# The mixtures of 14 experts: three of TensorE's counts folded into one, and the turned chunks moved two pairs of tiles earlier

### What is the reference?

```python
x = h.reshape(N, 128)                               # h is the layernorm of x
probs = softmax(x @ gate_w.T)                       # 14 experts
top2_p, top2_i = top_k(probs, 2)
w = top2_p / max(top2_p.sum(-1), 1e-10)
hh = gelu(einsum('nd,edf->nef', x, w1) + b1)        # d = 128, f = 256
all_out = einsum('nef,efd->ned', hh, w2) + b2
moe = w[:, 0:1] * all_out[n, top2_i[:, 0]] + w[:, 1:2] * all_out[n, top2_i[:, 1]]
result = clip(x + moe, -100, 100)                   # and then x + 0.5 * result
```

### What does the change do?

The transposes of a chunk, and the first products, no longer count on semaphores of their own, but for the first two of each. Who waited for them now waits for a count of the second products (`s_dn`) that comes later in PE's order: for the first product of pair k, the second product of pair k - 2, which PE does right behind it; for a chunk turned at pair k, the second product of pair k. A chunk is turned five pairs ahead of its first use in PE's loop, not three (at pair 0 at the earliest), and ACT copies it after the Gelu of the pair behind the one at which it is turned.

```diff
-    TURN = {HEADS[c] // 2 - 3: c for c in range(2, len(HEADS))}
+    TURN = {max(HEADS[c] // 2 - 5, 0): c for c in range(2, len(HEADS))}
+    TURNED = {c: k + 1 for k, c in TURN.items()}
+    assert len(TURN) == len(HEADS) - 2
...
+        def turning(c):
+
+            return (s_tr, c + 1) if c < 2 else (s_dn, TURNED[c])
+
+        def upped(k):
+
+            return (s_up, k + 1) if k < AHEAD else (s_dn, k - AHEAD + 1)
+
...
                     if b:
-                        sp.wait_ge(s_tr, c - NC + 1)
+                        sp.wait_ge(*turning(c - NC))
...
                         mm = pe.transpose(PS[:, c % 2, j * P:(j + 1) * P], xg[:, k, j, :], IDN[:, :])
-                    mm.then_inc(s_tr, 1)
+                    if c < 2:
+                        mm.then_inc(s_tr, 1)
...
-                    mm.then_inc(s_up, 1)
+                    if k < AHEAD:
+                        mm.then_inc(s_up, 1)
...
                 def turned(c):
-                    act.wait_ge(s_tr, c + 1)
+                    act.wait_ge(*turning(c))
                     if c >= 2:
-                        act.wait_ge(s_up, HEADS[c - 1] // 2)
+                        act.wait_ge(*upped(HEADS[c - 1] // 2 - 1))
...
                 for k in range(PAIRS):
-                    act.wait_ge(s_up, k + 1)
-                    if k >= UB:
-                        act.wait_ge(s_dn, k - UB + 1)
+                    act.wait_ge(*upped(k))
...
                     routing(k)
-                    if k in TURN:
-                        turned(TURN[k])
+                    if k - 1 in TURN:
+                        turned(TURN[k - 1])
```

### Where does the old version spend its time?

How to read it: one execution, slowest core, us unless ns; L and a number is a source line. 1 busy time by engine, 2 the same in 40 slices (tenths; PEclk the granted TensorE clock), 3 DMA queues, 4 the chain that set the end, 5 groups by cost and what they waited for, 6 DMA issues and landing times. The chain is left out here.

```text
span 3985.4 us, 60421 instructions
## 1 busy us (share of the span) xinstructions
PE 3596.6 (90%) x20845; PEld 1571.1 (39%) x20845; DVE 3108.4 (78%) x7157; ACT 2039.5 (51%) x3136; POOL 1267.7 (32%) x1378
## 2 busy tenths in 40 slices
PE   5999999988888869999999898776999999999976
PEld 2222222254444441222222444663444444444476
DVE  7899999747756679999999378666677777777666
ACT  2577777841144524777777512442444444444454
POOL 1010011001123110011011013463666667677655
PEclk9799999999999987999999999887999999999998
DMA  4211211230020023211211500342000000000034
GB/s 110 68 52 51 58 52 51 83 101 0 20 60 1 1 62 82 58 52 51 58 52 44 159 0 13 99 133 75 2 2 2 2 2 11 4 5 9 2 110 135
DMA packets 330713, 192.86 MB, mean 48 GB/s; under 512 B 172194, under 2 KB 285626, under 8 KB 330410
## 3 DMA queue, kind: packets, MB, share of 16 engines
q1 hardware_dynamic: 314634, 155.93, 14.7%
q0 software_dynamic: 14048, 32.79, 2.9%
q10 hardware_dynamic: 1728, 0.28, 0.0%
HBM read 119.74 MB, written 67.90 MB: 47 GB/s over the span
## 5 line engine op out<-in xcount | busy, mean ns | idle before, releaser
L877 DVE TENSOR_REDUCE ra_mh<-PS 128x1 f32<-128x512 f32 x2048 | 1309.5, 685 | 59.8 <-PE PS L737 39.7
L819 ACT ACTIVATE ra_p<-PS 128x1024 f32<-128x1024 f32 x1024 | 992.0, 1018 | 314.3 <-PE PS L745 313.9
L754 PE MATMUL PS<-ra_p,ra_va 128*32 128x512 f32 x4096 | 569.1, 608 | 0.3
L745 PE MATMUL PS<-ra_q,ra_k 75*128 75x512 bf16 x2048 | 539.8, 384 | 3.9 <-ACT ra_p L819 1.5
L2717 ACT ACTIVATE ca_p<-PS 128x1024 f32<-128x1024 f32 (+3 forms) x384 | 304.9, 810 | 368.7 <-PE PS L2610 360.6
L2788 POOL TENSOR_TENSOR ca_s<-ca_s,ca_p 128x1024 f32<-128x1024 f32 (+3 forms) x256 | 414.0, 1617 | 65.2 <-ACT ca_p L2717 44.5
L737 PE MATMUL PS<-ra_k,ra_q 48*128 48x512 bf16 x1024 | 409.7, 401 | 17.0 <-DMA ra_qo<-q_parts 16.4
L737 PE MATMUL PS<-ra_ko,ra_qo 48*128 48x512 bf16 x1024 | 410.5, 401 | 9.2 <-DVE ra_mh L877 9.2
L737 PEld LDWEIGHTS PS<-ra_k,ra_q 48*128 48x128 bf16 x1024 | 95.0, 93 | 663.6 <-DVE ra_mh L877 373.3
L2606 PE MATMUL PS<-ca_q,ca_k 64*128 64x512 f32 (+3 forms) x1536 | 318.8, 495 | 0.0
L2627 PE MATMUL PS<-ca_p,ca_v 128*64 128x512 f32 (+3 forms) x1536 | 290.3, 498 | 1.6 <-POOL ca_p L2777 1.5
(11 more groups left out here) (270 smaller groups left out, 5541.1 us busy)
## 6 DMA issues: line engine op xcount, KB each, us to landing
ra_k<-k_parts SPq DMA_DIRECT2D x128, 144.0 KB
ra_q<-q_parts SPq DMA_DIRECT2D x128, 144.0 KB
ao_ot<-o_heads SPq DMA_DIRECT2D x16, 1024.0 KB, 8.6
o_heads<-rp_rot POOLq DMA_DIRECT2D x122, 128.0 KB, 3.6
f_xg<-expert_tokens SPq DMA_DIRECT2D x56, 256.0 KB, 4.2
expert_outputs<-f_yb SPq DMA_DIRECT2D x56, 256.0 KB, 2.3
expert_tokens<-X SPq DMA_DIRECT2D x28, 256.0 KB, 3.7
q_parts<-rp_parts SPq DMA_DIRECT2D x48, 128.0 KB, 2.4
```

Source lines behind the costliest of these rows:

```text
L745: mm = pe.matmul(PS[:, j, :], K[0:KROWS, ub, j, (step % KT) * P:(step % KT + 1) * P], Q[0:KROWS, ub, j, (step // KT) * BT:(step // KT + 1) ...
L754: mm = pe.matmul(PS[VW * j:VW * (j + 1), 4, :], VA[:, ub, step % KT, j, :], PR[:, s % 2, j, :], start=(s % KT == 0), stop=(s % KT == KT - ...
L819: act.activation(PR[:, s % 2, PH * pair:PH * (pair + 1), :], PS[:, PH * pair:PH * (pair + 1), :], ACT.Exp, scale=float(DH) ** -0.5).then_i ...
L877: dve.tensor_reduce(mh[:, pair, KT * odd + t, h:h + 1], PS[:, 5 + number % 3, :], AX.X, ALU.max).then_inc(s_bank[number % 3], 1)
```

### What were the times without the change?

| | |
|---|---|
| time, median of 3 runs | 3981.51 us (3978.48 to 3984.64) |
| the profiled execution's own time | 3988.04 us |
| its span in the profile | 3985.4 us |
| mean granted TensorE clock | 0.957 |
| PE / DVE / ACT / POOL busy, whole span | 90% / 78% / 51% / 32% |
| first mixture of 14: first product's first and last start in it | 2518.6 us; the stage ends near 2665 us |
| second mixture of 14 | from near 3806 us; the last first product starts at 3949.8 us |

### Did it help?

About level: a run takes 0.19% more time than it did.

The changed kernel is slower: 3992.55 us median of 28 runs (3986.48 to 4001.61) against 3985.98 us of the kernel before (3978.48 to 3990.44, 28 runs). The ratio is 1.0019, 95% interval 1.0013 to 1.0025, which is 7.6 us (5 to 10) on 3986 us; the two medians themselves lie 6.6 us apart. The kernel before stood at 3981.51 us by its first 3 runs and stands at 3985.98 us by 28, so 4.5 us of the distance to any time that was forecast from the first figure is no work of the change. The profiled execution took 3990.16 us, span 3988.4 us, mean granted clock 0.958.

A forecast was written before the change was run, and what follows sets the result against it. The prediction took PE to set the pace where the change acts. Its terms, -4 us for ACT's waits, +2 us for later Gelus and +4 us for late loads, summed to +2 us: 3983.5 us, predicted as 3983 us, range 3974 to 3991.

The forecast's parts named there:

- 4 us gained: PE's waits that ACT ends (2.2, 1.5, 0.6 us in the first mixture): half counted as gained, 2 us a mixture, 4 in both.
- Gelus that start later: Gelu released 0.9 us later, showing only at ACT's table reloads and the pipeline's drain: 1 us a mixture, 2 in both.
- late loads: First chunk of each next sequence, loaded behind a store, lands late: 0.7 us at three boundaries a mixture, 4 in both.
- slow rival: First two chunks at each boundary land 1 us or more late, unhidden: 12 us in both mixtures, 3992 us; slower: 0.18.
- the transposes' own time only moves: Transposes turned earlier in PE's loop: their own time only moves, so the sum holds no term for it.
- the signals that TensorE no longer sends: Counts that PE signals beside its matmuls, removed by the change: they take no visible time.

### Why was the prediction wrong?

The forecast was 3983 us (3974 to 3991), practically no change, from 3981.5 us: 4 us gained, 2 us lost by Gelus that start later, 4 us lost by late loads. Measured were 3992.55 us, which is 7.6 us more than the kernel before (ratio 1.0019, 1.0013 to 1.0025).

The miss of 9 us in the time has two parts. 4.5 us of it is the starting point: the kernel before takes 3985.98 us by 28 runs and not the 3981.5 us of the first three. The other 4.6 us are steps of the forecast (+2 us forecast, +6.6 us between the medians). That the ratio still lies within 0.2%, to which I gave 0.70, is by a hair and partly luck, since the gain behind it did not come. Luck is also that my slow rival named 3992 us: it wanted two late chunks at each of six changes of sequence, 12 us, and only two waits, 1.0 and 1.4 us, cost time.

**The main cause.** The change gains nothing for TensorE, which sets the pace, and it delays it in three ways: by chunks that its transposes ask for before they are loaded, by Gelus that a later count holds back, and at places where transposes were hidden and are not now. In some executions a fall of the clock comes on top. Counted pair by pair in one trace of each kernel, as the start of every pair's second product from the start of its mixture's loop, both loops of 60 pairs together lose 9.2 us. The first two parts were taken away by runs of their own; the other two are read from the traces:

- Late loads, 2.3 us. With the loads issued one store earlier the loss in pairs 38 to 42 fell from 3.0 to 0.7 us, of which late loads give 0.2 to 0.4 us back later; the whole kernel's ratio went from 1.0019 to 1.0013, which its interval (1.0004 to 1.0023) does not tell apart. The same edit on the kernel before changed nothing there (0.02 us).
- Gelus held back, 2.4 us. With the first products' own count put back, the loss of pairs 10 to 16 fell from 1.8 to 0.1 us and that of the last pair from 0.8 us to nothing. The ratio was 1.0007 (0.9998 to 1.0017). The larger part, 1.7 us, is one copy per mixture: ACT (ScalarE) stands at the copy of the second sequence's first chunk, which the later count releases 0.9 us later than the own count would, and the next Gelu stands behind it. With the loads early and the copies of the sequences' first chunks moved behind that Gelu, the 1.8 us were gone too.
- The half clock, 1.6 us in an execution that has it. In the second mixture the granted clock fell to 0.50 after an idle time of 2.01 us; two of the five traced kernels with chunks turned five pairs ahead showed it, the changed kernel among them.
- Earlier transposes, about 1 us at the start of the two loops, and more later on. With the loads earlier and the count back, 3.8 us of loss stayed. 1.6 us of it is the fallen clock, 0.4 us a half clock that lasted longer at the start, about 1 us what the start loses in all five kernels, and 0.4 us the pairs 38 to 42 of the second mixture; the remaining 0.4 us are small steps. In the changed kernel the longer half clock at the start made 0.7 us.

**The gain of 4 us did not come: this step failed.** I had taken half of TensorE's waits that ACT ends, 2 us a mixture, as saved when ACT no longer stands at turned chunks. With late loads and held Gelus both taken away, those waits did fall, from 7.5 to 4.2 us over both mixtures, but TensorE's waits for VectorE's weight copies rose from 21.4 to 26.4 us. The kernel before has nine waits that ACT ends. With late loads and held Gelus taken away, none of the nine is shorter (three are the same to 0.01 us, six longer by 0.2 to 0.3 us), and seven of them are ended by VectorE's weights. The longest, before and then in that run (first products are L2189 and L2200, the copy of weights L2323), and that run's waits in the first mixture, where the kernel before has 11.6 us for weights:

```profile
3875.63 1.13 PE L2189 MATMUL PS<-f_xT,f_wb 128*128 128x128 f32 x8 [1.79 <-ACT f_hh L2253]
...
3875.80 1.54 PE L2200 MATMUL PS<-f_xT,f_wb 128*128 128x128 f32 x8 [2.01 <-DVE f_wb L2323]
...
PE PS L2200 <- DVE f_wb L2323: 16.1, 20, 1.8
PE PS L2211 <- ACT f_hh L2264: 0.9, 1, 0.9
```

The wait that ACT ended had VectorE's right behind it. A wait has to be checked for what would have ended it next before its end is counted as gain.

**That the transposes' own time only moves was half right.** Those of the third chunk now stand ahead of the first second product, where nothing hides them. With the clock's part taken off, the start of the loop loses 0.43 to 0.46 us in the first mixture and 0.46 to 0.52 us in the second. Turned one pair earlier in the kernel before, the third chunk alone cost 0.4 us by the same estimate (0.8 us as measured) to the end of the first mixture and nothing lasting in the second, so what costs the second mixture its 0.5 us is not shown. And where TensorE waits for VectorE, the transposes of a two-tile chunk now fill a gap that those of four tiles filled, 0.2 us less hidden. I gave these no price.

**Gelu's later start was priced nearly right, at 2 us for 2.4, but partly by luck.** I placed it where the pipeline drains, where it is (0.8 us), and where ACT reloads its table. The copy that blocks ACT's queue (1.7 us) I had not seen: I compared Gelu's release with its need and not the releases of everything ahead of it in ACT's order.

**Late loads were priced too high, at 4 us for 2.3,** and at the wrong boundary. I worked out 0.6 us at the first change of sequence from a load of 4.2 us; that load landed after 3.0 us, in time. The waits that cost came at the last change, 1.0 us in the first mixture and 1.4 us in the second, where TensorE has no other wait; I had said that there it would cost all.

**What was right:** the signals that TensorE no longer sends take no visible time. The Trainium skill, "TensorE: Matmul & The Clock Gate", section "The cost: per-tile semaphore tail", says that when the matmul of every tile of a packed group increments a semaphore, the increments serialize, about 26 ns each. Here single increments, one for the eight matmuls of a first product, do not show in the throughput: from pair 28 to pair 38 of the first mixture, where TensorE never waits, ten pairs take 20.05 us in the kernel before, 20.05 us in the changed one, and 20.05 us with the count put back.

**What stays open.** The times of the single runs have intervals of 0.1% to either side, so the shares rest on the traces, one execution each. The times say only that the four kernels from which parts were taken away (ratios 1.0013, 1.0007, 1.0007 and 1.0006) all came out nearer to the kernel before than the changed one (1.0019), within intervals that overlap. Whether the longer idle time makes the clock's fall likelier than before was not settled (two of five traces against none of three). Why the same idle time is followed by half clock in one execution and not in another is open as well.

### What carries over to other kernels?

Before two counts are folded into a later one, go through the consumer's whole queue: what waits for the later count holds back everything behind it, even if that has its own operands long since. Work moved ahead of its place has its inputs asked for earlier, so look at the places where those inputs are loaded latest and the pacing engine has no slack. Dropping signals from matmuls gains nothing where the engine already runs without gaps.

### What did the runs show of the hardware?

The loops repeat almost exactly: the lag between two kernels (the start of each pair, counted from the loop's start, minus the same in the other) stays within 0.01 us over ten pairs where only TensorE paces, and jumps at single instructions. This resolves parts of 0.5 us in one trace each, when medians of ten runs have intervals of 4 us to either side.

An idle time of 2.01 us of TensorE was followed by half clock in two of five executions that share this idle time and differ only in their counts, their loads and the place of a copy. It costs 1.6 us here, not much less than late loads (2.3 us) or held Gelus (2.4 us).

Where a loop starts at half clock, the time until the full clock is granted differed between executions by up to 3.3 us (2.9 to 6.3 us in the second mixture), and the loop's start shifted by about half of the difference. It has to be taken off before parts of 0.5 us at the start are read.
